# Attention of a transformer layer: the loop over rounds of units written out on every engine

## The chip, the cores and the metric

The kernel runs on one core of a Trainium2 chip. The core has a matrix engine (TensorE, PE in the profile, with its weight loads listed as PEld), VectorE (DVE), ScalarE (ACT), GpSimd (POOL) and SyncE (SP), which here only issues DMAs. Each engine takes its own list of instructions in order; semaphores make one wait for another. The metric is the device time in microseconds.

## The reference

One transformer layer on x of 2 x 2048 x 512 in fp32, with 16 heads of 32 features and a feed-forward width of 2048. All is computed:

```python
h = _ada_norm(x, cond, ln1_g, ln1_b, ada1_w, ada1_b)
q = _apply_rotary(_split_heads(h @ wq + bq), sin, cos)
k = _apply_rotary(_split_heads(h @ wk + bk), sin, cos)
v = _split_heads(h @ wv + bv)
scores = einsum('bhqd,bhkd->bhqk', q, k) / sqrt(32)
attn = softmax(where(attn_mask[:, None, None, :], scores, -inf))
x = x + einsum('bhqk,bhkd->bhqd', attn, v).reshape(...) @ wo + bo
h = _ada_norm(x, cond, ln2_g, ln2_b, ada2_w, ada2_b)
return x + gelu(h @ ff_w1 + ff_b1) @ ff_w2 + ff_b2
```

## The kernel before

Four stages stand one behind the other: set-up, projections, attention and feed-forward. The change is in `attention_stage` alone.

Attention works in units. A unit is 512 queries (CH) of a group of four heads of one batch entry; there are 2 x 4 groups (NBG = 8) with four units each (NQ), so 32 units (NU). Keys, values and queries of a group lie in buffers of two, two and four slots (`kst`, `vst`, `qst`).

In a unit TensorE (`unit_body`) goes through 16 key tiles in eight pairs (PAIRS). For each tile and head it computes a block of transposed scores (`scores`, line 1196, into a ring of three buffers, `st_ps`), and beside each one a block of plain scores (`max_block`, line 1156, into a ring of three, `max_ps`), from which VectorE finds the largest score of each query for the next unit, the first 16 blocks of it a unit earlier still (`block_maximum`, line 1099). Once a unit the maxima are turned (`guard_rows`, line 1168), split into two parts by VectorE and stored into rows of the query buffer by SP (`store_guard`). ScalarE takes the exponential of each transposed block (line 1074). GpSimd adds key tiles in pairs (`add_pair`, line 1011). TensorE then multiplies with the values two tiles late (`products`, line 1211) and sums the pairs two late (`sums`, line 1222). A pair of key tiles is thus eight score blocks, eight maximum blocks, two products and one sum, in an order written out by hand.

At the end of a unit ScalarE copies out the products and sums, SP sends the sums through memory to be inverted by VectorE and spread, GpSimd multiplies, and SP stores the result. SP also loads the next queries in each unit, and in the first unit of each group the keys and values of the next one (`load_group`, `load_values`).

Every engine has the same outer structure: work ahead of the first unit, then a loop of the hardware's own instructions (`Fori`) of four rounds, each of eight units (BODY) written out, then what is left over. The loop's counter `it` is held in a register of each engine. The number of the unit, `it * BODY + u + 1`, is therefore a register expression: a wait for a semaphore whose value grows with the unit is preceded by a step that works that value out (ALU_OP or FUSED_REGOPS in the trace), and addresses of DMAs that depend on the group are worked out likewise. At the end of a round stand a step of the counter and a conditional branch (COMPARE_BRANCH; line 1259 on TensorE, 1061 on ScalarE, 1139 on VectorE, 1027 on GpSimd, 973 on SP). The feed-forward stage has a loop of the same kind, of three rounds (line 1313), which stays.

Of the kernel before, what the change touches and what calls it, by code (L numbers as in the profile page):

```python
# [28 lines left out]
NBG = B * FT  # L29
# [790 lines left out]
def attention_stage(nc, d, keep):  # L820
# [4 lines left out]
    with ExitStack() as ctx:  # L825
# [74 lines left out]
        with nc.Block() as block:  # L900

            @block.sync
            def _(sp):
# [12 lines left out]
                def load_values(bg, kp):  # L916
                    g, b = bg % FT, bg // FT
                    sp.dma_start(vst[:, kp], d["v"][bass.ds(b * S, S), bass.ds(g * P, P)].rearrange("(k p) n -> p k n", p=P))\
                      .then_inc(v_loaded[kp], 16)

                def load_queries(bg, qq, slot):
                    g, b = bg % FT, bg // FT
                    tok = bass.ds(b * S + qq * CH, CH)
                    hi, lo = (d["qk"][0][p][bass.ds(g * P, P), tok].rearrange("(h e) t -> e h t", e=HD) for p in range(2))
                    for n, src in enumerate((hi, hi, lo)):
                        sp.dma_start(qst[n * HD:(n + 1) * HD, slot], src).then_inc(q_loaded[slot], 16)

                def store_guard(unit, par):


                    sp.wait_ge(max_used, START + first_use(unit) + GUARD_AT + 1)
                    for n in range(2):
                        sp.dma_start(qst[ROW_GUARD + n:ROW_GUARD + n + 1, par % NSLOT].rearrange("o h (t q) -> o (h t) q", q=P),
                                     guard_row[:, par % 2, n, :]).then_inc(guard_stored[par % 2], 16)
# [10 lines left out]
                def sums_to_parts(before):  # L945

                    sp.wait_ge(out_copied, 2 * (before + 1))
                    sp.dma_start(d["sums"], l_sb[0:P:HD, :]).then_inc(sums_stored, 16)
                    sp.wait_ge(sums_stored, 16 * (before + 1))
                    sp.dma_start(l_part[:, :], d["sums"].rearrange("h (j i) -> (h j) i", i=LCOLS)).then_inc(sums_parted, 16)  # L950
# [19 lines left out]
                for n in range(2):  # L970
                    sp.dma_start(kst[ROW_GUARD:ROW_GUARD + 2, n], d["guard_keys"]).then_inc(rows_ready, 16)
                store_guard(0, 0)
                with sp.Fori(0, NBG // 2) as it:
                    for u in range(BODY):
                        unit = it * BODY + u + 1

                        sp.wait_ge(scores_ready, GH * KT * unit)
                        n = u + 2
                        load_queries((it * 2 + n // NQ) % NBG, n % NQ, n % NSLOT)
                        sums_to_parts(unit - 1)  # L980
                        inverses_to_rows(unit - 1)
                        if u % NQ == 0:

                            load_group((it * 2 + u // NQ + 1) % NBG, (u // NQ + 1) % 2)
                            load_values((it * 2 + u // NQ + 1) % NBG, (u // NQ + 1) % 2)
                        store_guard(unit, u + 1)
                        store_out(unit - 1, u % 2, (it * 2 + (NQ * NBG + u - 1) // NQ) % NBG, (u - 1) % NQ)
# [7 lines left out]
            @block.gpsimd  # L995
            def _(pool):
                start(pool, started["gpsimd"])

                pool.memset(probs[:, (KT - LAG) % NSLOT:, :, :], 1.0).then_inc(pool_consts, 1)
                pool.memset(psum2[:, :, :, :], 1.0).then_inc(pool_consts, 1)  # L1000
                pool.wait_ge(pool_consts, 2)

                def add_pair(unit, j):

                    for hp in range(2):
                        heads = slice(2 * hp, 2 * hp + 2)
                        k = 2 * j

                        pool.wait_ge(sums_used, PAIRS * unit + j - 1)
                        pool.wait_ge(probs_ready, GH * (KT * unit + k + 1) + 2 * hp + 2)  # L1010
                        pool.tensor_tensor(psum2[:, j % 2, heads, :], probs[:, k % NSLOT, heads, :],  # L1011
                                           probs[:, (k + 1) % NSLOT, heads, :], ALU.add).then_inc(sums_ready, 1)

                def split_low(before, par):

                    pool.wait_ge(ohi_ready, before + 1)
                    pool.tensor_tensor(ohl[:, par, 1, :], of[:, :], ohl[:, par, 0, :], ALU.subtract).then_inc(olo_ready, 1)

                def multiply(before):

                    pool.wait_ge(inv_spread, 16 * GH * (before + 1))

                    pool.wait_ge(ohi_ready, before)
                    pool.wait_ge(olo_ready, START + before)
                    pool.tensor_tensor(of[:, :], o_sb[:, :], inv_sum[:, :], ALU.mult).then_inc(of_ready, 1)

                with pool.Fori(0, NBG // 2) as it:
                    for u in range(BODY):
                        unit = it * BODY + u + 1
                        for j in range(PAIRS):  # L1030
                            add_pair(unit, j)
                            if j == MULTIPLY_AFTER:
                                multiply(unit - 1)
                        split_low(unit - 1, u % 2)
                multiply(NU)
                split_low(NU, NU % 2)

            @block.scalar
            def _(act):
                start(act, started["scalar"])  # L1040

                def copy_outputs(before):

                    act.wait_ge(probs_used, KT * (before + 1))

                    act.wait_ge(of_ready, START + before)
                    act.activation(o_sb[:, :], o_ps[:, :], ACT.Copy, scale=keep["sc"][:, C_SO:C_SO + 1]).then_inc(out_copied, 1)

                def copy_sums(before):
                    act.wait_ge(sums_used, PAIRS * (before + 1))  # L1050

                    act.wait_ge(sums_stored, 16 * before)
                    act.activation(l_sb[:, :], l_ps[:, :], ACT.Copy).then_inc(out_copied, 1)

                def split_high(before, par, pair):
                    act.wait_ge(of_ready, START + before + 1)

                    act.wait_ge(o_stored[par], 32 * (pair + 1))
                    act.activation(ohl[:, par, 0, :], of[:, :], ACT.Copy).then_inc(ohi_ready, 1)

                with act.Fori(0, NBG // 2) as it:
                    for u in range(BODY):
                        unit = it * BODY + u + 1
                        for kt in range(KT):
                            for hd in range(GH):
                                n = GH * (u * KT + kt) + hd
                                act.wait_ge(scores_ready, GH * (KT * unit + kt) + hd + 1)
                                if hd == 0:

                                    act.wait_ge(probs_used, KT * unit + kt - NSLOT + 1)  # L1070
                                if hd % 2 == 0 and kt % 2 == 0:

                                    act.wait_ge(sums_ready, 2 * (PAIRS * unit + kt // 2 - NSLOT // 2) + hd // 2 + 1)
                                act.activation(probs[:, kt % NSLOT, hd, :], st_ps[:, n % RING, :], ACT.Exp,  # L1074
                                               scale=keep["sc"][:, C_ALPHA:C_ALPHA + 1]).then_inc(probs_ready, 1)
                            if kt == LAG - 1:
                                copy_outputs(unit - 1)
                            if kt == 2 * LAG - 1:
                                copy_sums(unit - 1)
                            if kt == KT - 2:  # L1080
                                split_high(unit - 1, u % 2, it * (BODY // 2) + u // 2)
                copy_outputs(NU)
                copy_sums(NU)
                split_high(NU, NU % 2, NU // 2)

            @block.vector
            def _(dve):
# [48 lines left out]
                for j in range(AHEAD):  # L1136
                    block_maximum(j, (j - NUSE) % RING, 0, j)
                beside(0, -1)
                with dve.Fori(0, NBG // 2) as it:
                    for u in range(BODY):  # L1140
                        beside(it * BODY + u + 1, u)
                reciprocals(NU)
# [2 lines left out]
            def _(pe):  # L1145
# [110 lines left out]
                for acc in (o_ps, l_ps):  # L1256
                    for hd in range(GH):
                        pe.matmul(acc[hd * HD:(hd + 1) * HD, :], ones[:, :], psum2[:, 0, hd, :], start=True, stop=False)
                with pe.Fori(0, NBG // 2) as it:
                    for u in range(BODY):  # L1260
                        unit_body(it * BODY + u + 1, u, it)
                for n in range(LAG):
# [358 lines left out]
```

## Time and profile before

| what | value |
|---|---|
| median of 3 runs | 2834.38 us (2833.38 to 2835.77) |
| the profiled execution's own time | 2828.88 us |
| its span | 2827.1 us, mean granted TensorE clock 0.976 |
| PE busy | 2699.4 us, 95% of the span |
| DVE, ACT, POOL busy | 1849.3 (65%), 1640.6 (58%), 1605.6 us (57%) |
| first `st_ps` block of the unit loop | 428.44 us |
| last `l_ps` sum of the stage | 2018.85 us |
| instruction packets on queue 8 | 246, 4.03 MB |

The span runs from the first to the last instruction of one profiled execution; its own time has what lies around that as well. Times in rows are microseconds from the start of the span, in brackets the idle time of the engine ahead of an instruction and what ended it. PEclk is the clock that the throttle granted to TensorE, as a share of 2.4 GHz. Durations of matmuls overlap, since they are pipelined: the pace of TensorE is read from one start to the next.

### The profile page before, as it was taken

To read this page: it belongs to the slowest core of one execution; us is meant where nothing else is said; L and a number is where in the kernel's file an instruction comes from. 1 tells how busy PE (TensorE), PEld (TensorE's weight loads), DVE (VectorE), ACT (ScalarE), POOL (GpSimd) and SP (SyncE) were. 2 spreads that over 40 slices of the span, in tenths; PEclk is the share of its full clock that TensorE was granted. 3 is DMA by queue.
4 is the path that set the end of the run, shared out by engine and by line. 5 is a ranking of instruction groups with operands and counts; after the bars stand their busy time and mean duration, and the time that the engine had idled before them with its cause. 6 is when DMAs were issued, how large, how long until landed. Compare 5 with 4: busy or idle time off the path is not lost. (4 is left out here: it accounts for less than half of the span.)

```text
span 2827.1 us, 76643 instructions
## 1 busy us (share of the span) xinstructions
PE 2699.4 (95%) x27921; PEld 1216.8 (43%) x27921; DVE 1849.3 (65%) x3152; ACT 1640.6 (58%) x2595; POOL 1605.6 (57%) x843
## 2 busy tenths in 40 slices
PE   5989969999999999999999999999689999999999
PEld 4444415443333444464334454334244444444444
DVE  6878568888878888888888888888432332233221
ACT  2334307888878888878888888888432133123312
POOL 1656617787878888878888878878522102201210
PEclk9999959999999999999999999999899999999999
DMA  6566332002002020020020020020201011101100
GB/s 221 181 184 193 104 76 56 20 25 57 18 24 57 25 50 27 26 54 25 20 62 20 21 63 16 25 57 25 76 0 46 1 45 45 46 0 45 45 15 16
DMA packets 120227, 149.50 MB, mean 53 GB/s; under 512 B 20370, under 2 KB 85010, under 8 KB 118846
## 3 DMA queue, kind: packets, MB, share of 16 engines
q1 hardware_dynamic: 119006, 143.74, 17.2%
q8 instruction: 246, 4.03, 0.6%
q14 instruction: 107, 0.87, 0.1%
q10 hardware_dynamic: 868, 0.86, 0.1%
HBM read 101.54 MB, written 42.75 MB: 51 GB/s over the span
## 5 line engine op out<-in xcount | busy, mean ns | idle before, releaser
L1099 DVE TENSOR_REDUCE block_max<-max_ps 128x1 f32<-128x512 f32 x2128 | 1345.9, 684 | 270.9 <-PE max_ps L1156 260.3
L1074 ACT ACTIVATE probs<-st_ps,sc 128x512 f32<-128x512 f32 x2048 | 1269.7, 685 | 333.0 <-PE st_ps L1196 326.3
L1011 POOL TENSOR_TENSOR psum<-probs 128x1024 f32<-128x1024 f32 x512 | 1206.3, 2377 | 368.1 <-PE l_ps L1222 368.1
L1156 PE MATMUL max_ps<-kst,qst 97*32 97x512 f16 x8512 | 869.0, 389 | 27.2 <-DMA kst<-mask_add 24.2
L1196 PE MATMUL st_ps<-qst,kst 99*32 99x512 f16 x8192 | 821.5, 380 | 11.0 <-issue 7.5
L1211 PE MATMUL o_ps<-probs,vst 128*32 128x512 f32 x4112 | 538.3, 593 | 0.0
L1156 PEld LDWEIGHTS max_ps<-kst,qst 97*32 97x32 f16 x8512 | 254.9, 97 | 438.5 <-DVE block_max L1099 260.5
L1196 PEld LDWEIGHTS st_ps<-qst,kst 99*32 99x32 f16 x8192 | 244.6, 96 | 366.3 <-ACT probs L1074 140.8
L1391 PE MATMUL u_ps<-hC,w 128*128 128x512 f16 x1536 | 333.7, 379 | 1.1 <-POOL hC L1523 0.7
L1401 PE MATMUL y_ps<-w,gh 128*128 128x512 f16 x1536 | 334.0, 379 | 0.0
L1523 POOL TENSOR_TENSOR hC<-hfC,hC 128x512 f16<-128x512 f32 x32 | 36.0, 1159 | 476.9 <-ACT hC L1477 476.9
L1222 PE MATMUL l_ps<-psum,ones 128*32 128x512 f32 x2064 | 269.6, 592 | 2.4 <-POOL psum L1011 2.4
L1457 DVE SCALAR_TENSOR_TENSOR gh<-gf,sc,gh 128x512 f16<-128x512 f32 x128 | 102.8, 808 | 247.4 <-ACT gh L1495 247.4
L1391 PEld LDWEIGHTS u_ps<-hC,w 128*128 128x128 f16 x1536 | 150.2, 98 | 183.4 <-ACT hC L1477 1.5
L1401 PEld LDWEIGHTS y_ps<-w,gh 128*128 128x128 f16 x1536 | 150.4, 98 | 179.6
L1483 ACT ACTIVATE gf<-u_ps,b,sc 128x512 f32<-128x512 f32 x128 | 99.6, 778 | 202.1 <-PE u_ps L1391 185.7
L1477 ACT ACTIVATE hC<-hfC 128x512 f16<-128x512 f32 x32 | 20.2, 630 | 323.6 <-DVE hfC L1443 322.4
L1450 DVE SCALAR_TENSOR_TENSOR xsC<-y_ps,sc,xsC 128x512 f32<-128x512 f32 x32 | 24.0, 751 | 250.8 <-PE y_ps L1401 250.8
L1211 PEld LDWEIGHTS o_ps<-probs,vst 128*32 128x32 f32 x4112 | 137.6, 111 | 90.1 <-issue 1.3
L738 ACT ACTIVATE qhl<-turned 128x512 f16<-128x512 f32 x64 | 40.3, 630 | 162.9 <-POOL turned L793 162.9
L793 POOL TENSOR_TENSOR turned<-turned 128x512 f32<-128x512 f32 x64 | 79.9, 1268 | 56.6 <-DVE turned L648 56.6
L648 DVE SCALAR_TENSOR_TENSOR turned<-qk_ps,bias_qk,scaled_table 128x512 f32<-128x512 f32 x128 | 87.8, 743 | 32.5 <-PE qk_ps L606 28.5
(114 smaller groups left out, 1550.6 us busy)
## 6 DMA issues: line engine op xcount, KB each, us to landing
raw<-in_L_cond_ff_w SPq DMA_DIRECT2D x16, 1024.0 KB, 7.7
kst<-k_hi SPq DMA_DIRECT2D x18, 512.0 KB
vst<-v SPq DMA_DIRECT2D x9, 1024.0 KB, 11.4
qst<-q_hi SPq DMA_DIRECT2D x68, 128.0 KB, 2.8
inv_sum<-inverses SPq DMA_DIRECT2D x132, 64.0 KB, 2.0
xs<-in_x SPq DMA_DIRECT2D x8, 1024.0 KB, 10.5
v<-vt SPq DMA_DIRECT2D x8, 1024.0 KB, 5.6
xsC<-in_x SPq DMA_DIRECT2D x8, 1024.0 KB, 8.2
```

What stands on the lines that cost most here:

```text
L648: dve.scalar_tensor_tensor(out=turned[:, slot, 2 * odd + n, :], in0=qk_ps[:, banks + odd, :], scalar=keep["bias_qk"][:, w, m, odd:odd + 1] ...
L1011: pool.tensor_tensor(psum2[:, j % 2, heads, :], probs[:, k % NSLOT, heads, :], probs[:, (k + 1) % NSLOT, heads, :], ALU.add).then_inc(sums ...
L1074: act.activation(probs[:, kt % NSLOT, hd, :], st_ps[:, n % RING, :], ACT.Exp, scale=keep["sc"][:, C_ALPHA:C_ALPHA + 1]).then_inc(probs_rea ...
L1099: dve.reduce_max(block_max[:, par, j // NQ, j % NQ:j % NQ + 1], max_ps[:, slot, :], AX.X).then_inc(max_used, 1)
L1156: mm = pe.matmul(max_ps[c:c + HD, use % RING, :], qst[0:rows, u % NSLOT, hd, qt * P + c:qt * P + c + HD], kst[0:rows, u // NQ % 2, hd, kc ...
L1196: mm = pe.matmul(st_ps[c:c + HD, (GH * KT * u + n) % RING, :], kst[0:NROWS, u // NQ % 2, hd, kt * P + c:kt * P + c + HD], qst[0:NROWS, u % ...
L1211: mm = pe.matmul(o_ps[cols, :], vst[:, u // NQ % 2, kt, cols], probs[:, kt % NSLOT, hd, :], start=kt == 0, stop=kt == KT - 1)
L1222: mm = pe.matmul(l_ps[hd * HD:(hd + 1) * HD, :], ones[:, :], psum2[:, j % 2, hd, :], start=j == 0, stop=j == PAIRS - 1)
L1391: mm = pe.matmul(u_ps[:, m % 2, :], keep["w1"][:, wp, f, m * P:(m + 1) * P], h[:, par, hp, f, :], start=n == 0 and f == 0, stop=n == 2 and ...
L1401: mm = pe.matmul(y_ps[:, t % 2, :], gh[:, gp, m, t * P:(t + 1) * P], keep["w2"][:, wp, m, :], start=n == 0 and m == 0, stop=n == 2 and m = ...
L1457: dve.scalar_tensor_tensor(out=gh[:, 1, m, :], in0=gf[:, m % 2, :], scalar=keep["sc"][:, C_SG:C_SG + 1], in1=gh[:, 0, m, :], op0=ALU.mult, ...
L1483: act.activation(gf[:, m % 2, :], u_ps[:, m % 2, :], ACT.Gelu, scale=keep["sc"][:, C_1:C_1 + 1], bias=keep["b1"][:, m:m + 1]).then_inc(gel ...
```

## The change

On each of the five engines the hardware loop over the four rounds becomes a loop of the program that writes the instructions. All 32 units then stand in each engine's list one behind the other, `it` and `unit` are plain numbers, and the values of waits and the addresses of DMAs are constants. Order and number of matmuls, activations, reductions, additions and DMAs stay.

```diff
-                with sp.Fori(0, NBG // 2) as it:
+                for it in range(NBG // 2):
                     for u in range(BODY):
                         unit = it * BODY + u + 1
...
-                with pool.Fori(0, NBG // 2) as it:
+                for it in range(NBG // 2):
                     for u in range(BODY):
                         unit = it * BODY + u + 1
...
-                with act.Fori(0, NBG // 2) as it:
+                for it in range(NBG // 2):
                     for u in range(BODY):
                         unit = it * BODY + u + 1
...
-                with dve.Fori(0, NBG // 2) as it:
+                for it in range(NBG // 2):
                     for u in range(BODY):
                         beside(it * BODY + u + 1, u)
...
-                with pe.Fori(0, NBG // 2) as it:
+                for it in range(NBG // 2):
                     for u in range(BODY):
                         unit_body(it * BODY + u + 1, u, it)
```

## Rows read from the trace of the kernel before

**Rows 1.** The page: busy time, share of the span and instructions of each engine.

```profile
PE 2699.4 (95%) x27921; PEld 1216.8 (43%) x27921; DVE 1849.3 (65%) x3152; ACT 1640.6 (58%) x2595; POOL 1605.6 (57%) x843
```

**Rows 2.** Busy time by window: PE, PEld, DVE, ACT, POOL, clock, DMA share, GB/s.

```profile
428.40:2020.00 1591.60, 1575.61 (x22596) 695.03 (x22588) 1322.86 (x2176) 1317.99 (x2146) 1281.93 (x576) 1.00 0.14 35
```

**Rows 3.** PE's waits, 430 to 2022 us: waiter, releaser, total us, times, longest.

```profile
PE st_ps L1196 <- issue: 7.5, 3, 2.7
PE st_ps L1196 <- ACT probs L1074: 3.5, 4, 0.9
...
PE max_ps L1156 <- DVE block_max L1099: 1.4, 2, 0.9
PE max_ps L1156 <- issue: 1.1, 1, 1.1
```

**Rows 4.** PE in order of time: start us, duration us, line, instruction; undisturbed pair.

```profile
428.44 0.39 PE L1196 MATMUL st_ps<-qst,kst 99*32 99x512 f16 x4
...
434.52 0.42 PE L1196 MATMUL st_ps<-qst,kst 99*32 99x512 f16 x4
```

**Rows 5.** PE in order of time, around the first back edge.

```profile
815.13 0.39 PE L1196 MATMUL st_ps<-qst,kst 99*32 99x512 f16 x4
...
824.08 0.62 PE L1196 MATMUL st_ps<-qst,kst 99*32 99x512 f16 x4 [2.71 <-issue]
...
833.23 0.39 PE L1196 MATMUL st_ps<-qst,kst 99*32 99x512 f16 x4
```

**Rows 6.** PE in order of time, around the second back edge.

```profile
1215.02 0.39 PE L1196 MATMUL st_ps<-qst,kst 99*32 99x512 f16 x4
...
1223.51 0.40 PE L1196 MATMUL st_ps<-qst,kst 99*32 99x512 f16 x4 [2.24 <-issue]
...
1229.85 0.50 PE L1196 MATMUL st_ps<-qst,kst 99*32 99x512 f16 x4
```

**Rows 7.** PE in order of time, around the third back edge.

```profile
1611.49 0.39 PE L1196 MATMUL st_ps<-qst,kst 99*32 99x512 f16 x4
...
1620.26 0.40 PE L1196 MATMUL st_ps<-qst,kst 99*32 99x512 f16 x4 [2.52 <-issue]
```

**Rows 8.** Line 1259, TensorE's queue: count, shortest/median/longest ns, first and last us.

```profile
L1259 PEldq COMPARE_BRANCH  x4: 83/3528/3846, 819.9 to 2012.5; - x4
```

**Rows 9.** ACT in order of time, at the first back edge.

```profile
824.93 1.36 ACT L1074 ACTIVATE probs<-st_ps,sc 128x512 f32<-128x512 f32 x2 [3.67 <-PE st_ps L1196]
```

**Rows 10.** Feed-forward loop: line 1313 on TensorE's queue, and PE in order of time.

```profile
L1313 PEldq COMPARE_BRANCH  x3: 83/3396/3647, 2256.0 to 2640.8; - x3
...
2259.72 2.54 PE L1391 MATMUL u_ps<-hC,w 128*128 128x512 f16 x11
```

**Rows 11.** Busy time by window: behind the first edge, and feed-forward.

```profile
824.10:830.40 6.30, 6.30 (x52) 2.25 (x56) 2.87 (x5) 3.19 (x5) 3.26 (x2) 0.50 0.13 43
...
2059.00:2827.00 768.00, 755.74 (x3536) 348.59 (x3536) 220.58 (x394) 201.49 (x291) 115.18 (x92) 1.00 0.08 28
```

**Rows 12.** PE in order of time, at the end of a load of keys.

```profile
663.26 0.39 PE L1156 MATMUL max_ps<-kst,qst 97*32 97x512 f16 x4
664.59 0.40 PE L1196 MATMUL st_ps<-qst,kst 99*32 99x512 f16 x3 [0.94 <-ACT probs L1074]
```

**Rows 13.** DMA packets, MB, share: whole span; 648 to 664 us; 668 to 684 us.

```profile
q8 instruction: 246, 4.03, 0.6%
...
q1 hardware_dynamic: 2679, 2.87, 78.7%
q8 instruction: 1, 0.02, 0.5%
...
q8 instruction: 2, 0.03, 1.0%
```

**Rows 14.** Register steps ahead of waits on TensorE's queue, lines 1194 and 1153.

```profile
L1194 PEldq ALU_OP  x1980: 32/32/36, 428.7 to 2011.3; - x198
...
L1153 PEldq ALU_OP  x2008: 32/32/33, 429.8 to 2012.1; - x183
```

## The prediction, made before the run

> **What bounds the kernel now.** I read the page's busy shares first: TensorE (PE) is busy for 95% of the span, no other engine for more than 65% [rows 1]. In the attention stage it is closer still: in the window 428.40 to 2020.00 us PE is busy 1575.61 of 1591.60 us at a granted clock of 1.00, while VectorE (DVE) has 1322.86, ScalarE (ACT) 1317.99 and GpSimd (POOL) 1281.93 us of work [rows 2]. So the stage ends with TensorE, and the change can only give back what TensorE doesn't use: some 16 us of idle time, and time at a lower clock. The chain of waits is of no help here, as it reaches back only to the feed-forward stage.
>
> The view of who waited for whom says where the idle time lies [rows 3]. Three waits of `st_ps` with the releaser "issue" (the engine waited for nothing that the profile shows) hold 7.5 us, 2.5 us each. There are three back edges in a loop of four rounds. Seven other waits (4, 2 and 1 in the rows, none over 1.1 us) hold 3.5 + 1.4 + 1.1 = 6.0 us.
>
> To price the back edges I compare whole pairs of key tiles, since idle time leaves out what a lower clock takes. An undisturbed pair (16 score and maximum blocks, two products, one sum) takes 434.52 - 428.44 = 6.08 us from its first `st_ps` to that of the next pair [rows 4].
>
> - First edge: the pair ahead takes 824.08 - 815.13 = 8.95 us, 2.87 too many, and the row at 824.08 shows 2.71 us of idle time ended by "issue". The next takes 833.23 - 824.08 = 9.15 us, 3.07 too many, its matmuls at 0.65 us for 0.39 [rows 5].
> - Second edge: 1223.51 - 1215.02 = 8.49, 2.41 too many; then 1229.85 - 1223.51 = 6.34, 0.26 too many [rows 6].
> - Third edge: 1620.26 - 1611.49 = 8.77 us, 2.69 too many [rows 7]; behind it I see nothing lost.
>
> Sum: 2.87 + 3.07 + 2.41 + 0.26 + 2.69 = 11.3 us.
>
> What happens there: on TensorE's queue the branch at the end of the loop takes 83 ns when it falls through (the minimum, the last round) and 3846 ns at most where it is taken, with a median over the four of 3528 [rows 8]. ACT stands still at the same place for 3.67 us [rows 9]. Its row names PE as the releaser, so I can't tell how much of that is its own loop.
>
> **The change part by part.** It removes three taken branches on each of five engines, and with the loop counter the register work that makes a wait's value. It adds no wait, moves no instruction past another, and issues the same DMAs in the same order on SP. `unit` becomes a constant.
>
> *The back edges: 11.3 us.* TensorE's next instruction is then the one behind in memory. The same branch in the feed-forward loop takes 3.4 to 3.6 us too, yet the matmuls run through it: the row at 2259.72 has no idle time ahead of it [rows 10]. There no matmul waits closely on another engine and the sequencer runs ahead. In attention each block waits for a buffer of a ring of three, so the branch starts only when the last block is about to run, and is seen whole. That is why I count it in full here. ACT's and DVE's edges go with PE's; if TensorE alone stopped waiting, theirs would be next. The work behind is no obstacle: PE needs 8 x 6.08 = 48.6 us for a unit, DVE 1322.86 / 32 = 41.3, ACT 41.2, POOL 40.1 [rows 2, 4]. Bounds: 7.97 us (2.87 + 2.41 + 2.69) if the slow clock comes at some other place, 11.3 if it goes. I take 11.3: a mean clock that rounds to 1.00 over 1591.60 us leaves room for at most 10 us more at half speed [rows 2]. The 6.3 us behind the first edge have a granted clock of 0.50, that is 1.2 GHz, after 2.7 us of standstill. The feed-forward stage keeps 1.00 (2.4 GHz) with PE busy 755.74 of 768.00 us, so running without a break has not lowered it here [rows 11].
>
> *The loads of the next group.* One of the seven short stops is at 664.59: 1.33 us from the block before where 0.22 is usual, so 1.11 lost [rows 12]. Its releaser is named as ACT, which had long finished. It lies at the end of a load of the next group's keys and values: queue 1 moves 2.87 MB in the 16 us window up to it. In that window one instruction packet of queue 8 moves; in a quiet window of the same length two [rows 13]. I read it as TensorE's program coming late. That queue carries 4.03 MB in 246 packets, 16.4 KB each [rows 13], for 2 x 27921 matmuls and weight loads [rows 1] and some 5000 register steps: about the whole executed stream, so the loop's body was fetched anew in every round already, and writing it out makes no more of these. Seven stops at 1.11 are 7.8 us.
>
> Here the constants matter. The register step ahead of a block's wait stands 1980 times on the score line and 2008 times on the maximum line, at 32 ns [rows 14]; with the loop's counter known it has nothing to work out. That is 3988 of about 50,200 instructions of the stage on this queue (45,184 in rows 2), 8%, and some more with the doubled waits. I call it 10%: a packet lasts 8.8 us for 8.0. A packet 0.8 us later in need leaves 0.3 of each 1.11. But all packet ends move in the code, so a request can also fall deeper into the load. Bounds: from 7.8 gained to 7.8 lost (each stop doubled). I take 5.0, the row's own 0.8 x 7 = 5.6 less a little for the new places.
>
> By the Trainium skill (Runtime: NRT & Kernel Launch, Instruction fetch mechanics) a taken branch out of the fetched window stalls until its target is fetched, and a long program's fetch is mostly hidden. The branch row agrees for TensorE; the stop at 664.59 is where this case speaks against "mostly hidden".
>
> *The other engines.* Their register steps go too. They are not the bound, so I count 0; if one became the bound, the 7 us per unit between 41.3 and 48.6 would have to be used up first.
>
> Sum: 11.3 + 5.0 = 16.3 us. Profiled execution: span 2827.1 to 2810.8, its time 2828.88 to 2812.6. The runs' median is 2834.38, 5.5 us above the profiled execution; I let that difference stand and forecast 2834.38 - 16.3 = 2818.1.
>
> **The rivals.**
>
> 1. *The stops at the loads stay.* If they aren't the fetch, or the new places are as bad, only the edges come back: 2834.38 - 11.3 = 2823.1. For it: the rows name ACT and DVE as releasers. Against it: both had finished, and the missing packet. The Trainium skill (DMA: Bandwidth & Descriptors, Queues, rings and completion order) has each DMA engine take turns between queues packet by packet; by it a fetch would not wait out a load, and this rival would be the forecast. The packet count [rows 13] speaks against it.
> 2. *The clock dips at other places.* Three stretches like that behind the first edge cost 3 x 3.07 = 9.2: 2834.38 - 16.3 + 9.2 = 2827.3. Against it: the feed-forward stage [rows 11].
> 3. *The break is there anyway.* ACT's 3.67 us at the same place [rows 9] may be a late packet of their own at that point, not the branch. Then PE finds its ring full and only the clock's 3.3 us come back: 2831. Against it: each of the three long waits of PE is put down to no other engine [rows 3].
> 4. *Slower: the straight program is fed worse.* Place: packet ends everywhere in the stage. Price: 1.11 us for a late packet [rows 12]. With a packet each 8.8 us there are 1591.6 / 8.8 = 181. The gain to use up is 11.3 + 7.8 = 19.1 us, so it decides from 18 late ones, one in ten. With one in four late: 45 x 1.11 - 19.1 = +31, so 2865. Against it: the loop's body was new to the queue in every round already, and the table of PE's waits holds seven such stops in 1590 us [rows 3].
>
> That the change doesn't do what it says is possible for the register steps alone (they could stay as separate waits with as many instructions); then rival 1's time follows.
>
> **How the numbers follow.** Forecast 0.60 (its own range 2814 to 2822: the load term between 1 and 7.8, and 1 us of scatter); rival 1 0.20; rival 2 0.07; rival 3 0.08; rival 4 0.05. A difference under 0.2%, 5.7 us, can't be told from none; the border on the fast side is 2828.7. Forecast and rivals 1 and 2 lie below it: faster 0.87. Rival 3: same 0.08. Rival 4: slower 0.05. The range must take in rivals 1 and 2 and a full gain of 11.3 + 7.8 (2815.3) with some more from the small losses that I didn't price: 2811 to 2828, which leaves out some 0.15.
>
> **What would show it.** Right: no idle time near 393 and 787 us after the stage's first score block, no stretch at 0.50 in the stage, pairs of 6.08 us through the places where rounds met; the register steps gone from the lines of the score and maximum blocks, and queue 8 with some 20 packets fewer. Idle time at the loads under 2 us in sum would bear out the second term; 6 us as before would make it rival 1. Wrong: "issue" waits on PE at many places, or ACT and DVE each near 49 us a unit.

## The result and the profile after

The changed kernel takes 2810.89 us (median of 6 runs, 2807.45 to 2812.64); the kernel before, beside it, 2834.15 us (6 runs, 2830.57 to 2835.77). The ratio is 0.9917, 95% interval 0.9905 to 0.9930: 23.3 us less, where 16.3 were forecast. The time lies just under the lower end of the range, 2811. The profiled execution took 2808.97 us, 19.9 less than the profiled one of before.

The page of the changed kernel: span, busy time, and the queue that carries TensorE's program.

```profile
span 2807.2 us, 66550 instructions
PE 2691.2 (96%) x27921; PEld 1196.5 (43%) x27921; DVE 1845.8 (66%) x3152; ACT 1637.8 (58%) x2595; POOL 1605.7 (57%) x843
...
q8 instruction: 221, 3.62, 0.5%
```

The work is the same to the instruction (compare [rows 1]): 27921 matmuls, 3152, 2595 and 843 instructions. What went are some 10,000 register steps and branches (76643 instructions before). Queue 8 moves 221 packets where it moved 246 [rows 13].

Busy time by window over the stage (columns as in [rows 2]), and the 11 us behind the place where the first back edge stood:

```profile
427.80:1999.70 1571.90, 1569.53 (x22592) 675.66 (x22588) 1323.00 (x2176) 1315.10 (x2145) 1281.80 (x576) 1.00 0.14 35
820.00:831.00 11.00, 11.00 (x171) 5.00 (x164) 9.13 (x15) 9.63 (x16) 10.25 (x5) 1.00 0.21 51
```

PE's idle time in the stage falls from 16 to 2.4 us, and what is left is one wait at the very end. The waits of PE from 430 to 2022 us, the answer to [rows 3]:

```profile
PE op_ps L1369 <- DMA os<-o_lo: 20.5, 1, 20.5
PE l_ps L1222 <- POOL psum L1011: 2.3, 1, 2.3
```

The first row belongs to the next stage. Neither the three waits on "issue" nor the seven short ones are there. PE in order of time, where rounds one and two met (first `st_ps` of three pairs, as in [rows 5]):

```profile
813.35 0.39 PE L1196 MATMUL st_ps<-qst,kst 99*32 99x512 f16 x4
...
819.62 0.40 PE L1196 MATMUL st_ps<-qst,kst 99*32 99x512 f16 x4
...
825.69 0.40 PE L1196 MATMUL st_ps<-qst,kst 99*32 99x512 f16 x4
```

819.62 - 813.35 = 6.27 and 825.69 - 819.62 = 6.07 us, where 8.95 and 9.15 stood. The first pair keeps 0.20 us more than an undisturbed one.

For the length of the stage I take the first and the last start of the sums, which this view gives for every kernel (line and operation: shortest/median/longest ns, first to last start in us). Before and after:

```profile
L1222 PE MATMUL l_ps<-psum,ones x2064: 589/592/617, 433.7 to 2019.3; 128*32 128x512 f32 x188
```

```profile
L1222 PE MATMUL l_ps<-psum,ones x2064: 590/592/617, 433.0 to 2000.1; 128*32 128x512 f32 x188
```

That is 1585.6 and 1567.1 us: 18.5 of the span's 19.9 us come from inside the stage. I call this the stage length below.

### The profile page after: what moved, and what is told of

The parts are those of the page before. It is cut to its first block and busy times, and to the rows that moved or that the text cites. A ratio compares the mean times of both kernels' runs of the same rounds, so it can differ in the third digit from the quotient of the medians.

```text
span 2807.2 us, 66550 instructions
## 1 busy us (share of the span) xinstructions
PE 2691.2 (96%) x27921; PEld 1196.5 (43%) x27921; DVE 1845.8 (66%) x3152; ACT 1637.8 (58%) x2595; POOL 1605.7 (57%) x843
## 5 line engine op out<-in xcount | busy, mean ns | idle before, releaser
L1156 PEld LDWEIGHTS max_ps<-kst,qst 97*32 97x32 f16 x8512 | 248.3, 97 | 439.1 <-DVE block_max L1099 269.6
L1196 PEld LDWEIGHTS st_ps<-qst,kst 99*32 99x32 f16 x8192 | 238.0, 96 | 359.2 <-ACT probs L1074 204.0
## 6 DMA issues: line engine op xcount, KB each, us to landing
vst<-v SPq DMA_DIRECT2D x9, 1024.0 KB, 11.9
```

Source lines behind the costliest of these rows:

```text
L1156: mm = pe.matmul(max_ps[c:c + HD, use % RING, :], qst[0:rows, u % NSLOT, hd, qt * P + c:qt * P + c + HD], kst[0:rows, u // NQ % 2, hd, kc ...
L1196: mm = pe.matmul(st_ps[c:c + HD, (GH * KT * u + n) % RING, :], kst[0:NROWS, u // NQ % 2, hd, kt * P + c:kt * P + c + HD], qst[0:NROWS, u % ...
```

## The experiments

The theory: the gain has two sources. Each taken branch makes an engine wait for its program, and PE's own is the one that counts. At the loads of keys and values a packet of PE's program is held back, and with fewer instructions per unit PE no longer runs dry. The main rivals: the other engines' loops do it; or the stops at the loads belong to the loop and have nothing to do with how many instructions there are.

### e1: only TensorE written out

```diff
-                with pe.Fori(0, NBG // 2) as it:
+                for it in range(NBG // 2):
```

> Only TensorE's units are written out; SP, GpSimd, ScalarE and VectorE keep their loops. Theory: each engine's own taken branch stops it for some 3 us (in the trace before, ScalarE takes no new step from 820.46 to 823.53 and VectorE none from 820.73 to 824.08), so TensorE, which can run only three blocks ahead of them, still stops at the three places for 1 to 2.5 us each; the stops at the loads go with TensorE's register steps (7.5 us). Time 8 to 15 us under before. Rival: the pauses of ScalarE and VectorE were only waiting for TensorE; then no stop is left at the three places and the time is that of the change, 23 us under before.

2812.72 us, ratio 0.9933 (0.9916 to 0.9950) to 2830.58 us of before in the same comparison: 17.9 us less. PE's waits, 430 to 2025 us, and PE, ACT and DVE in order of time at the first of the three places:

```profile
PE l_ps L1222 <- POOL psum L1011: 2.4, 1, 2.4
PE st_ps L1196 <- ACT probs L1074: 0.4, 2, 0.2
...
822.50 0.40 PE L1196 MATMUL st_ps<-qst,kst 99*32 99x512 f16 x4 [0.17 <-ACT probs L1074]
...
821.76 2.42 ACT L1074 ACTIVATE probs<-st_ps,sc 128x512 f32<-128x512 f32 x4 [1.93 <-PE st_ps L1196]
...
822.23 1.89 DVE L1099 TENSOR_REDUCE block_max<-max_ps 128x1 f32<-128x512 f32 x3 [2.25 <-PE max_ps L1156]
```

ACT and DVE still stand for 1.93 and 2.25 us at their own back edges while PE goes on. Their rows name PE as releaser, but PE's first score and maximum blocks of the new round, started at 819.97 and 820.19 us, were done by 820.4 and 820.6: all but the first 0.5 to 0.6 us of each pause is their own. PE feels little of it: the stage is 2002.7 - 433.4 = 1569.3 us, 2.2 more than in the changed kernel, or 0.7 for each place. So the theory held in kind, but 1 to 2.5 us for each place was too much, and the gain is larger than the 8 to 15 us expected: the rings of three cover most. The stops at the loads are gone with PE's stream alone.

### e2: everything but TensorE written out

```diff
-                with sp.Fori(0, NBG // 2) as it:
+                for it in range(NBG // 2):
...
-                with dve.Fori(0, NBG // 2) as it:
+                for it in range(NBG // 2):
```

(and likewise for GpSimd and ScalarE)

> SP, GpSimd, ScalarE and VectorE are written out; only TensorE keeps its loop and its register steps. Theory: TensorE's edges (2.4 to 2.9 us each, with slow clock behind some) and the stops at the loads (7 of some 1.1 us) stay: time within 4 us of before. Rival: the stops come from the other engines' loops or from their share of the instruction fetch; then the seven stops at the loads go, 7 us faster, or the edges shrink to under 1 us, 8 us or more faster.

2829.76 us, ratio 0.9996 (0.9985 to 1.0007). PE's waits:

```profile
PE st_ps L1196 <- issue: 7.1, 3, 2.6
PE st_ps L1196 <- ACT probs L1074: 3.5, 4, 0.9
PE l_ps L1222 <- POOL psum L1011: 2.3, 1, 2.3
PE max_ps L1156 <- issue: 1.9, 1, 1.9
PE max_ps L1156 <- DVE block_max L1099: 1.2, 3, 0.6
```

Three edges and eight short stops, nearly as in [rows 3]. The theory held: the loops and register steps of the other four engines cost nothing that can be seen while PE keeps its own (the stage is 2019.5 - 434.0 = 1585.5 us, 0.1 less than before).

### e3: one back edge left

```diff
-                with pe.Fori(0, NBG // 2) as it:
+                with pe.Fori(0, NBG // 4) as it:
+                    ...  # the body
+                for it in range(NBG // 4, NBG // 2):
+                    ...  # the body again
```

(on every engine)

> Rounds 1 and 2 stay a loop on every engine (one back edge), rounds 3 and 4 are written out. Theory: the cost goes by the number of edges and by the units that still have register steps: one stop of 2.4 to 2.9 us at the one edge, stops at the loads only in the first half of the stage, so a third of the edges' cost and three of seven load stops are left: 13 to 16 us under before. Rival: the gain comes from the whole stream being straight (any loop left keeps the loss): under 8 us.

2817.33 us, ratio 0.9952 (0.9935 to 0.9969), 13.3 us less. PE's waits:

```profile
PE st_ps L1243 <- issue: 2.8, 1, 2.8
PE l_ps L1269 <- POOL psum L1026: 2.3, 1, 2.3
PE st_ps L1243 <- ACT probs L1097: 1.6, 2, 0.9
PE max_ps L1203 <- issue: 1.1, 1, 1.1
PE max_ps L1203 <- DVE block_max L1143: 0.6, 1, 0.6
```

One edge, and four short stops where the whole loop had seven or eight. The gain goes by edges and by units in the loop, as expected.

### e4: the kernel before once more

> The kernel before, unchanged, for a second profile and more times. The change gave 19.9 us between the two profiled spans and 23.3 us between the medians. Theory: what differs from run to run of the kernel before is how many of its three edges are followed by some 6 us at the lower clock (3.1 us each); a profile of about 2834 us shows two or three such stretches, one of about 2829 us only one. Rival: the difference comes from elsewhere (the stretches outside the attention stage, the launch): then the edges look alike in both profiles, whatever the time.

2831.82 us (10 runs, 2828.14 to 2835.89); its profiled execution took 2829.35 us. Behind the first and the second edge the profile shows the lower clock again. Busy time by window (columns as in [rows 2]):

```profile
826.00:834.00 8.00, 8.00 (x100) 3.16 (x96) 5.24 (x8) 5.72 (x9) 3.14 (x3) 0.79 0.23 72
1222.00:1230.00 8.00, 7.12 (x84) 2.95 (x88) 4.40 (x7) 4.45 (x8) 4.57 (x3) 0.79 0.16 47
```

A mean clock of 0.79 over 8 us is 3.4 us at 0.50: two short stretches where the first profile had one of 6.3. The stage is 2019.9 - 433.8 = 1586.1 us, 0.5 more than in the first. So where the slow stretches lie changes from run to run, and what they cost in sum hardly did. Both profiled executions fell in the lower part of the kernel's runs, so neither shows what makes a run of 2835 us. The mean granted clock of each run bears on it. Of 54 runs of this kernel beside the experiments, the 15 under 2830 us have a mean clock of 0.9774 and the 14 over 2834 us one of 0.9749. An estimate from these: 0.0025 of 2830 us is 7 us, about what lies between the two groups. So the longer runs had less clock, as the theory has it; in which stretches they lost it isn't shown.

### e5: the changed kernel once more, for the three below

> The changed kernel, unchanged, beside the three below on the same chip. Both theories: 2808 to 2813 us, no stop of TensorE at the loads nor where rounds met.

2811.01 us beside 2831.62 (13 runs, 2826.98 to 2837.33): ratio 0.9924 (0.9908 to 0.9941), stage 1998.2 - 430.9 = 1567.3 us. No stops.

### e6, e7, e13: instructions put back on TensorE's queue

Extra waits that are long fulfilled, ahead of every score and maximum block of the changed kernel: one in e6, two in e7, four in e13.

```diff
+                        pe.wait_ge(pool_consts, 2)
                         pe.wait_ge(max_used, START + free)
...
+                    pe.wait_ge(pool_consts, 2)
                     pe.wait_ge(probs_ready, GH * KT * unit + before)
```

> The changed kernel with one wait more ahead of each score and maximum block on TensorE (a constant that has long been reached): 128 more instructions a unit, about as many as the register steps that the change took. Theory: TensorE's program comes in packets, a load of keys and values holds one of them back, and the number of instructions in hand decides whether TensorE runs dry. With the packets again 8.1 us apart (8.8 in the changed kernel) the stops come back: 0.5 to 1.1 us at most of the eight loads, 3 to 8 us over the changed kernel. Rival: the stops belong to the loop (its fetch, or waits on registers); then there are none and the time is that of the changed kernel within 2 us.

2815.92 us, ratio 0.9940 (0.9923 to 0.9957); stage 2007.7 - 433.8 = 1573.9, 6.8 us over the changed kernel. Two of PE's waits, then PE in order of time at the second load, and the count of the extra steps at one of the two places:

```profile
PE st_ps L1200 <- issue: 2.1, 2, 1.3
PE max_ps L1158 <- issue: 0.8, 2, 0.5
...
659.64 1.04 PE L1215 MATMUL o_ps<-probs,vst 128*32 128x512 f32 x8
661.94 0.40 PE L1200 MATMUL st_ps<-qst,kst 99*32 99x512 f16 x4 [1.25 <-issue]
...
L1155 PEldq EVENT_SEMAPHORE  x2049: 51/51/51, 414.9 to 2000.7; - x187
```

The stops are back in a stream with no loop and no register step: "issue" at the loads, 661.94 being the block behind one. The rival (they belong to the loop) is out.

> As the one before with two more waits ahead of each score and maximum block: 256 more instructions a unit, packets 7.5 us apart. Theory: what is lost at a load grows by what two packets hold less, 1.2 us more than with one wait: 1.5 to 2.5 us at each of eight loads, 12 to 20 us over the changed kernel, and nothing lost elsewhere. Rival 1 (the loop): no stops, time within 2 us of the changed kernel. Rival 2 (the waits themselves slow TensorE's sequencer): the pairs get longer everywhere, not at the loads.

2816.12 us, ratio 0.9940 (0.9923 to 0.9956); stage 2006.9 - 433.7 = 1573.2, 6.1 us over the changed kernel. Here the experiment failed, not the theory: the second wait rides in the step of the first, 2049 and 2048 steps at the two places as in e6, so the dose was the same. Hence e13.

> The changed kernel with four waits more ahead of each score and maximum block, two instructions each; in e7_filled2 the second wait rode in the same instruction as the first (4249 wait steps on TensorE's queue after 4218), so that run had no larger dose than e6_filled. Now 256 more instructions a unit, packets 7.5 us apart. Theory (instructions in hand): the stops at the loads grow with the dose, 0.8 to 2 us more at each than in e6_filled: the stage 12 to 20 us longer than in the changed kernel, for 6.9 in e6_filled. Rival: stops as in e6_filled, 5 to 9 us; or the waits slow every pair, then pairs away from loads are over 6.2 us.

2819.73 us, ratio 0.9950 (0.9934 to 0.9967) to another set of runs of before (median 2834.73); stage 2012.5 - 433.7 = 1578.8, 11.7 us over the changed kernel. Of one place the two rows of extra steps, and the packets of queue 8:

```profile
L1154 PEldq EVENT_SEMAPHORE  x2080: 51/51/51, 424.6 to 2005.4; - x190
...
L1155 PEldq EVENT_SEMAPHORE  x2049: 51/51/51, 414.4 to 2005.6; - x187
...
q8 instruction: 253, 4.15, 0.6%
```

So 221, 236 and 253 packets on queue 8 go with 0, 6.8 and 11.7 us lost in the stage. By the ratios alone e6 and e13 can't be told apart (their intervals overlap), so the dose is read from the stages, one profile each.

Not all of the loss lies at the loads. In each unit one pair, the one in which the maxima are turned, takes longer than 6.07 us in every kernel here: mostly 6.40 in the changed kernel and 6.48 in e6, e7 and e13, which makes some 2 us over the 32 units. In e13 the pairs behind the three places where rounds met take 0.13 to 0.26 us too long as well. Away from the loads, from these places and from the very start of the stage all others take 6.07 us within 0.04, so the extra waits don't slow every pair. Over these usual lengths, the pairs at the loads hold 4.9 us in e6 (six of the eight loads, 0.3 to 1.4 us each) and 9.2 us in e13 (all eight, 0.2 to 2.0 us each). In the kernel before, with 246 packets, they hold 7.6 us, between the two as its packets are. So the loss at the loads grows with the dose, though the stage lost a little less than I had expected (12 to 20).

### e8, e9: the load cut in two

The values are loaded a unit later than the keys; e8 does so in the kernel before, e9 in e6.

```diff
                             load_group((it * 2 + u // NQ + 1) % NBG, (u // NQ + 1) % 2)
+                        if u % NQ == 1:
                             load_values((it * 2 + u // NQ + 1) % NBG, (u // NQ + 1) % 2)
```

> The kernel before, loop and all, with the values of the next group loaded one unit later than its keys, so that a load is 1.5 MB and then 1 MB. Theory: the shorter loads hold a packet back for a shorter time, and TensorE no longer runs dry: the seven or eight stops at the loads shrink from 1.1 to under 0.3 us each, 5 to 8 us under before; the three edges stay. Rival (the stops come from the loop or the registers, not from the loads): time of before within 2 us, stops in the same units.

2827.88 us, ratio 0.9988 (0.9978 to 0.9997), 3.7 us less; stage 2017.4 - 436.2 = 1581.2, 4.4 less than in the first profile of before. PE's waits:

```profile
PE st_ps L1197 <- issue: 7.4, 3, 2.8
PE l_ps L1223 <- POOL psum L1012: 2.4, 1, 2.4
PE max_ps L1157 <- DVE block_max L1100: 1.8, 3, 0.9
```

The edges stay, and of seven or eight short stops three are left, all at loads of keys shortly behind a back edge. More stayed than expected (3.7 us for 5 to 8), yet a change of the loads alone, with loop and registers untouched, takes the pairs at the loads from 7.6 us too long to 2.3. The stage gains less than that, as in this profile the pair behind each of the three edges is 1.7 us too long, 5.1 in sum, where the first profile of before has 3.07 + 0.26 = 3.3.

> The changed kernel with the extra wait ahead of each score and maximum block (as e6_filled) and with the values loaded a unit later than the keys (as e8_loads_apart). Theory: a stop needs both, few instructions in hand and a long load; with the load cut in two most of e6_filled's stops go: 2810 to 2813.5 us, under half of its 7.5 us of excess left. Rival (the extra waits cost by themselves): 2816 us as e6_filled.

2813.61 us, ratio 0.9939 (0.9922 to 0.9955); stage 2004.8 - 434.5 = 1570.3, 3.2 us over the changed kernel for 6.8 in e6. The time is 0.1 us over the range expected. The pairs at the loads are 1.3 us too long for 4.9 in e6; some 2 us of what is left is the longer pair in every unit, which both kernels have. So the same extra instructions cost a quarter at the loads once the load is cut: a stop takes both.

### e10, e14: a longer load

One more transfer of 1 MB per group (a copy that nothing reads) in the changed kernel, behind the values (e10) or ahead of the keys (e14).

```diff
+                            sp.dma_start(d["v_copy"][part[0], part[1]], d["v"][part[0], part[1]]).then_inc(copied, 16)
```

> The changed kernel with one more transfer of 1 MB behind each load of values (they are copied to a place in memory that nothing reads): the load of a group grows from 2.5 to 3.5 MB read, with 1 MB written. No loop, no register step, no instruction more on TensorE. Theory: a longer load holds a packet back longer than TensorE's instructions in hand last: stops at most of the eight loads, 1 to 5 us each, 8 to 40 us over the changed kernel. Rival (the loads as such do not stop TensorE once its stream is straight): within 2 us of the changed kernel.

2809.76 us, ratio 0.9924 (0.9908 to 0.9941), stage 2000.7 - 433.5 = 1567.2: nothing lost. The expectation missed.

> The changed kernel with the extra transfer of 1 MB of e10_load_more put ahead of the keys instead of behind the values. Theory: what holds a packet is the transfers queued before it on the same engines; behind the load the extra one came too late, ahead of it it holds the packet 2 to 4 us longer, past what TensorE has in hand: 1 to 3 us at most of the eight loads, 5 to 20 us over the changed kernel. Rival (a packet waits at most for a fixed part of a load): within 2 us of the changed kernel.

2809.77 us, ratio 0.9913 (0.9896 to 0.9930), stage 2002.4 - 435.7 = 1566.7: nothing lost either, though the values of a group now land 12.7 us after their issue for 11.9. In both the second load keeps the DMA engines busy some 3 us longer, yet the packets of queue 8 show no longer hold: of the gaps between two that follow each other, the longest in the stage is 14.5 us in the changed kernel, 14.7 in e10 and 15.2 in e14 (8.9 is usual). So a packet isn't held until the whole load is through; the rival in e14 (it waits for a limited part of it) fits. What sets that part I can't say from these runs.

### e11: the feed-forward loop written out too

```diff
-            with eng.Fori(0, NCH // 2 - 1) as i:
-                for par in range(2):
-                    body(i * 2 + par, par, False)
-            for par in range(2):
-                body(NCH - 2 + par, par, par == 1)
+            for c in range(NCH):
+                body(c, c % 2, c == NCH - 1)
```

(with the two tests for the first and last chunks changed to plain numbers)

> The changed kernel with the feed-forward stage's loop of three rounds written out too. Theory: there TensorE's sequencer runs ahead of its matmuls, so the taken branches of 3.4 and 3.6 us are covered: within 2 us of the changed kernel. Rival (a taken branch costs its own length anywhere): 6 to 7 us faster.

2810.45 us, ratio 0.9928 (0.9911 to 0.9944): no gain, as the theory said. A taken branch of 3.4 us is free where the sequencer is that far ahead.

### e12: rings counted through

```diff
-                    free = first_use(unit) if u == 0 and p < RING else use - RING + 1
+                    free = use - RING + 1
...
-                    before = 0 if u == 0 and n < RING else n - RING + 1
+                    before = n - RING + 1
```

(with the slots of both rings by `unit - 1` for `u` on the three engines that use them)

> The changed kernel with the slots of the two rings of three counted through from unit to unit; before and in the change they start anew every eight units, and TensorE waits there until all earlier blocks are used. Theory: the pairs at the three places where rounds met are 0.20 us longer than others in the changed kernel, and that is this wait; they become 6.07 us, 0.6 us less in all, too little to be seen in the time. Rival (the places keep something else of the loop): they stay 6.27 us.

2809.21 us, ratio 0.9924 (0.9907 to 0.9941), stage 1996.5 - 430.9 = 1565.6. PE in order of time, where rounds one and two met:

```profile
817.15 0.39 PE L1196 MATMUL st_ps<-qst,kst 99*32 99x512 f16 x4
...
823.23 0.39 PE L1196 MATMUL st_ps<-qst,kst 99*32 99x512 f16 x4
```

6.08 us: the last 0.20 is gone from each place. It has the lowest median of the kernels tried, but its runs (2806.14 to 2810.78) overlap those of the changed kernel, so by time alone it isn't shown to beat it.

## Why the prediction was right and wrong

The mechanism held: the back edges and the late packets are what came back. Two terms of the sum were mis-sized, both to the same side: the loads (5.0 us, measured 7.8) and the way from the profiled execution to the median (5.5 us, measured 1.9). The lower end of the range, 2811, let the loads give back all they cost, but kept those 5.5 us.

- **What bounds the kernel: right.** TensorE did, and its idle time and slow clock were what came back.
- **The back edges, 11.3 us: right, off by 0.6.** The three places keep 0.20 us each, which e12 shows to be the restart of the rings: 10.7 came back. They were PE's own (e2 keeps them whole, e1 leaves 0.7 each). The slow clock behind them went too, as the window of 1.00 at 820 to 831 us shows. That the branch waits for its program can be seen on queue 8: in the 9 or 10 us around each of the three edges (816 to 826, 1217 to 1226 and 1613 to 1622 us) three packets move in the kernel before and one in the changed one.
- **The loads, 5.0 us: the mechanism right, the size too small.** Stage 18.5 less 10.7 leaves 7.8 us, all that the prediction had put at the loads; the pairs at the loads themselves, 0.8 to 1.4 us too long at seven of the eight, make 7.6. The step that failed: "A packet 0.8 us later in need leaves 0.3 of each 1.11", with a little taken off for new places. Nothing was left: no pair at a load is over 0.1 us too long. The packet still comes late; one packet in the 16 us window around the second load and two in a quiet one, as in [rows 13]:

```profile
q8 instruction: 1, 0.02, 0.5%
...
q8 instruction: 2, 0.03, 1.0%
```

  The gap is nearly as long, too: two packets start 13.7 us apart there (643.0 and 656.6), 14.8 us in the kernel before (647.2 and 661.9), where 8.9 and 7.9 are usual. Only PE no longer runs dry before it comes. Perhaps a late packet has two packets' worth of instructions ahead of it and the longer time counts twice (2 x 0.8 = 1.6 us, over the 1.11); that would fit, but is argued, not shown, so why nothing was left stays open. What e6 and e13 show is the dose: 15 and 32 packets more, 4.9 and 9.2 us at the loads.
- **The Trainium skill on these two.** By the Trainium skill (Runtime: NRT & Kernel Launch, Instruction fetch mechanics) a taken branch to a place outside the fetched window stalls until that place is fetched. The trace agrees: TensorE's branch [rows 8], the extra packets around it, and ACT's and DVE's pauses in e1. By the Trainium skill (DMA: Bandwidth & Descriptors, Queues, rings and completion order) a DMA engine takes turns between its queues packet by packet, the rule behind rival 1. The trace differs in that a packet came late at the loads, 14.8 us after the one before it at the second; but the lateness doesn't grow with the load (e10, e14), which is nearer to that rule than to the theory put down for e14, that transfers queued ahead hold a packet.
- **Outside the stage: 1.4 us not foreseen.** 19.9 of span less 18.5; neither profile shows a place for it, and stretches around the stage move by as much between two profiles of the same kernel (the first sum at 433.0 and at 430.9 us in the changed one).
- **From span to median: wrong.** "I let that difference stand" carried 5.5 us over from before. It isn't a fixed part. The kernel before scatters from 2827 to 2838 us, and the three runs that the forecast started from lay in the upper half; in later sets of 19, 13, 7 and 7 runs its medians were 2830.58, 2831.62, 2831.85 and 2834.73, so a median near 2834 came up again, but was not the rule. The changed kernel lies 1.9 us above its profiled execution. Those 3.6 us, with 2.8 from the loads and 1.4 outside less 0.6 of the edges, are the 7.2 between 2818.1 and 2810.9. In the comparison of e5 the gain is 20.6 us.
- **The rivals.** Rival 1 (stops at the loads stay) is refuted, rival 2 (the clock dips elsewhere) too: between 428 and 1998 us the changed kernel has no stretch at the lower clock. Rival 3 has a grain of truth: ACT and DVE do have pauses of their own there (e1), but the rings hide most. Rival 4 (a straight program is fed worse) is refuted.

## What to carry to other kernels

A hardware loop costs at its back edge what the engine's sequencer can't cover: TensorE's taken branch took 3.4 to 3.8 us in both loops here, but cost 2.4 to 2.9 us each (and slow clock behind some) only in the loop where every block waits closely on another engine; in the other, writing it out gave nothing (e11). Look for "issue" waits as many as there are back edges, and compare whole repeats from start to start, since idle time leaves the slow clock out. Short stops of the bounding engine at large transfers, put down to engines that had long finished, may be its own program coming late: here fewer instructions on its queue took them all away, and a transfer cut in two took 5.2 of 7.6 us.

## What I had not expected of the hardware

A second wait on one instruction costs no second step (e7: 2049 steps for two extra waits, as for one), and four made two (e13), so waits are cheaper in instructions than their number says. A back edge of ACT or DVE shows as 1.9 and 2.3 us of standstill, though the branch itself took about 45 and 70 ns in the trace of before; only on TensorE does the branch's own row carry the time. And 1 MB more in a load held TensorE's program no longer than before (e10, e14).
